# Row sums on VectorE, masks of two tiles on the way back, and a new order of the first tiles

**Trace summary.** The page is one execution under the profiler, slowest core; times in us unless marked ns, Lnnn a source line. Parts: engine busy times, 40 slices in busy tenths (PEclk is TensorE's granted clock), DMA queues, the critical chain, the costliest instruction groups (busy, mean ns, idle before and its releaser), DMA issues. The chain is left out here.

```text
span 806.9 us, 15446 instructions; the slowest of 8 cores (803.1 to 806.9 us)
## 1 busy us (share of the span) xinstructions
PE 612.1 (76%) x4239; PEld 377.3 (47%) x4239; DVE 716.4 (89%) x4083; ACT 360.6 (45%) x1191; POOL 94.3 (12%) x112
## 2 busy tenths in 40 slices
PE   3964566666666666668788879797679799999996
PEld 2423343433443444346556656575335354445453
DVE  5788999999999999989999998979589978977893
ACT  3663455554555556665444444454123132232331
POOL 3330000000000000000000000000143531322211
PEclk9985555555555555555555555555599899999998
DMA  8121111111111211210100100000200000000000
GB/s 247 53 83 37 22 25 37 23 24 36 23 24 22 37 24 22 64 63 15 28 24 25 28 24 15 11 2 1 67 13 14 14 27 14 14 14 13 14 14 27
DMA packets 55476, 25.89 MB, mean 32 GB/s; under 512 B 44644, under 2 KB 45156, under 8 KB 55392
## 3 DMA queue, kind: packets, MB, share of 16 engines
q1 hardware_dynamic: 55392, 24.90, 12.5%
HBM read 19.66 MB, written 5.23 MB: 31 GB/s over the span
## 5 line engine op out<-in xcount | busy, mean ns | idle before, releaser
L638 PE MATMUL edge<-f_R,shift_back 64*64 64x2 f32 x636 | 117.8, 253 | 114.0 <-DVE f_R L598 109.4
L638 PEld LDWEIGHTS edge<-f_R,shift_back 64*64 64x64 f32 x636 | 90.4, 201 | 174.1 <-DVE f_R L598 174.1
L864 DVE TENSOR_TENSOR_SCAN b_N<-codes,b_N 64x33 f16<-64x33 f16 x636 | 136.4, 214 | 9.6 <-ACT codes L947 4.8
L670 ACT ACTIVATE f_u<-edge,big_edge 64x2 f32<-64x2 f32 x318 | 82.0, 258 | 134.8 <-PE edge L638 133.9
L947 ACT ACTIVATE codes<-edge,last_edge 64x2 f16<-64x2 f32 x318 | 83.7, 263 | 111.9 <-PE edge L911 109.4
L1726 PE MATMUL m_gu<-wgu,m_xT 128*128 128x512 f16 (+1 forms) x576 | 121.9, 369 | 2.7 <-DVE m_h L1608 2.2
L898 PE MATMUL b_sums<-b_X,ident 64*64 64x8 f16 (+1 forms) x1343 | 115.6, 193 | 0.0
L598 DVE TENSOR_TENSOR_SCAN f_R<-f_u,f_Dr 64x17 f32<-64x17 f32 x636 | 112.6, 177 | 1.2
L592 DVE TENSOR_TENSOR f_u<-f_R 64x16 f32<-64x16 f32 x636 | 103.0, 162 | 1.6 <-PEq L166 0.9
L898 PEld LDWEIGHTS b_sums<-b_X,ident 64*64 64x64 f16 x1343 | 100.7, 151 | 0.0
L911 PE MATMUL edge<-b_N,shift_on 64*64 64x2 f16 x318 | 66.7, 210 | 39.9 <-DVE b_N L864 34.3
(11 more groups left out here) (188 smaller groups left out, 1032.0 us busy)
## 6 DMA issues: line engine op xcount, KB each, us to landing
p_raw<-in_L_ffn_w_gate_dram SPq DMA_DIRECT2D x11, 256.0 KB, 2.8
p_raw<-in_L_ffn_w_up_dram SPq DMA_DIRECT2D x11, 256.0 KB, 2.8
f_Dr<-table SPq DMA_DIRECT2D x160, 16.0 KB, 1.8
d_xin<-in_x_dram SPq DMA_DIRECT2D x4, 512.0 KB, 7.4
table<-d_s SPq DMA_DIRECT2D x8, 256.0 KB, 2.0
m_craw<-in_ctx_dram SPq DMA_DIRECT2D x2, 1024.0 KB, 6.1
m_xin<-in_x_dram SPq DMA_DIRECT2D x8, 256.0 KB, 2.7
p_raw<-in_L_ffn_w_down_dram SPq DMA_DIRECT2D x8, 256.0 KB, 2.8
```

The lines of the kernel that those rows point to most:

```text
L638: nc.tensor.matmul(edge[:, (s // 2) % 2, 0:2], c["shift_back"][:, :], R[:, r - 1:r + 1, CW], start=True, stop=True).then_inc(shifted, 1)
L670: nc.scalar.activation(u[:, at:at + 2, 0], edge[:, (s // 2) % 2, 0:2], ACT.Identity, bias=c["big_edge"][0:PD, 0:1]).then_inc(placed, 1)
L864: nc.vector.tensor_tensor_scan(N[:, rho, 0:1 + 2 * CW], codes.halves(SLOTS - 1 - done), N[:, (rho + 1) % BODY, 0:1 + 2 * CW], 1.0, ALU.is_ ...
```

**Old kernel.**

| what | value |
|---|---|
| time, median of 2 runs | 807.89 us |
| the profiled execution's own time | 808.73 us |
| its span on the slowest core | 806.9 us (others 803.1 to 806.9) |
| VectorE (DVE) busy | 716.4 us, 89% of the span |
| TensorE (PE) matmuls busy | 612.1 us, 76% |
| ScalarE (ACT) busy | 360.6 us, 45% |
| GpSimd (POOL) busy | 94.3 us, 12% |
| scans of the way back, L864 | 136.4 us, 636 of 214 ns |
| column sums, L898 | 115.6 us, 1343 of 193 ns |
| shift matmuls of the way back, L911 | 66.7 us, 318 of 210 ns |
| placing on the way back, L947 | 83.7 us, 318 of 263 ns |
| weight transposes, L1297 | 62.7 us, 132 of 475 ns |

**Reference program.**

```python
def _align_one(small, large):          # small: ctx_1024, large: layernorm(x)
    D = _pairwise_euclidean(small, large)
    R = _dtw_cost(D)                   # r = d_ij + min(up, left, diag), row by row
    i_idx, j_idx, valid = _backtrack(R, T_small, T_large)
    contrib = small[i_idx] * valid[:, None].astype(small.dtype)
    return jnp.zeros((T_large, d), dtype=small.dtype).at[j_idx].add(contrib)

x = x + vmap(_align_one)(ctx_1024, _layernorm(x))
gate = fp4_linear(_layernorm(x), w_gate)
y = fp4_linear(_layernorm(x), w_up)
x = x + fp4_linear(silu(gate) * y, w_down)   # x: 16 x 512 x 512, hidden 1408
```

**Modification.** The sums over 17 columns go from TensorE's identity matmuls (with a copy by ScalarE) to a reduction on VectorE in a second row position of each chunk. That takes one weight step per chunk away from the way back, and two more weight units are done in coarse steps. On the way back VectorE also makes the masks of the second tile, except for context tile 0, and the context rows are split in 16 pieces instead of 32. GpSimd makes the third tile's masks after the second tile's normalisation; in the first tile's order the gate products stand earlier and the masks later. TensorE turns the first hidden chunk of tile 0 one gate/up pair later in turn 2, and does the last tile's down products of two chunks before it turns the third.

```diff
--- before.py
+++ after.py
@@ -687,7 +687,7 @@
-    LOW = 64
+    LOW = P
     LOWS = NT * D // LOW
     BOXES = range(NT - 1, 0, -1)
@@ -702,7 +702,8 @@
         self.craw, self.cparts = sb("craw", [P, NT, D]), sb("cparts", [P, NT, 2, D], F16)
         self.xin = sb("xin", [P, 2, D])
         self.first, self.last, self.up = sb("first", [P, NT, B]), sb("last", [P, NT, B]), sb("up", [P, 2, NT, B])
-        self.pa, self.path = sb("pa", [P, NT, P]), sb("path", [P, NT, P], F16)
+        self.pa, self.path = sb("pa", [P, NT, P]), sb("path", [P, 2, NT, P], F16)
+        self.pa1 = sb("pa1", [P, NT, P])
         self.c_loaded, self.x_loaded = sem("c_loaded"), [sem(f"x_loaded{n}") for n in range(2)]
         self.first_chi, self.clo, self.part_lo = sem("first_chi"), sem("clo"), sem("part_lo")
         self.boxed, self.shared = sem("boxed"), sem("shared")
@@ -736,13 +737,13 @@
             return nc.vector.tensor_scalar(up[:, 1, :, :], up[:, 1, :, :], KCODE + 1, S - 2, ALU.mult, ALU.add)
         return nc.vector.tensor_tensor(last, up[:, 1, :, :], last, ALU.add)
-    def box(self, k, i):
-
-
-        cols = self.c["columns"][:, 0:P]
+    def box(self, n, k, i):
+
+
+        cols, pa = self.c["columns"][:, n * P:(n + 1) * P], (self.pa, self.pa1)[n][:, i, :]
         if k == 0:
-            return self.nc.vector.tensor_scalar(self.pa[:, i, :], cols, self.first[:, i, 0:1], 1.0, ALU.is_ge, ALU.mult)
-        return self.nc.vector.scalar_tensor_tensor(self.path[:, i, :], cols, self.last[:, i, 0:1], self.pa[:, i, :],
+            return self.nc.vector.tensor_scalar(pa, cols, self.first[:, i, 0:1], 1.0, ALU.is_ge, ALU.mult)
+        return self.nc.vector.scalar_tensor_tensor(self.path[:, n, i, :], cols, self.last[:, i, 0:1], pa,
                                                    ALU.is_le, ALU.mult)
     def low(self, n):
@@ -765,27 +766,27 @@
             if n == 1:
                 dve.wait_ge(self.first_chi, NT * 2)
             self.low(n // 7)
-        elif n < 7:
+        elif 2 <= n < 7:
             self.decode(n - 2, later)
         elif n == 8:
             self.decode(5, later)
-        elif n < 15:
-            k, i = divmod(n - 9, NT - 1)
-            box = self.box(k, self.BOXES[i])
+        elif 9 <= n < 21:
+            (k, x), i = divmod((n - 9) // (NT - 1), 2), (n - 9) % (NT - 1)
+            box = self.box(x, k, self.BOXES[i])
             if k:
                 box.then_inc(self.boxed, 1)
-        elif n - 13 < self.LOWS:
-            self.low(n - 13)
+        elif 0 <= n - 19 < self.LOWS:
+            self.low(n - 19)
     def tensor(self, pe, n, al):
         i, part, half = self.BOXES[n // 4], n // 2 % 2, n % 2
         if n == 0:
-            pe.wait_ge(self.boxed, NT - 1)
+            pe.wait_ge(self.boxed, 2 * (NT - 1))
             pe.wait_ge(self.clo, NT)
         at = slice(half * D // 2, (half + 1) * D // 2)
-        last = self.nc.tensor.matmul(al[:, at], self.path[:, i, :], self.cparts[:, i, part, at], start=(n == 0),
+        last = self.nc.tensor.matmul(al[:, at], self.path[:, 0, i, :], self.cparts[:, i, part, at], start=(n == 0),
                                      stop=False, skip_group_check=True)
         if n == 11:
             last.then_inc(self.shared, 1)
@@ -801,7 +802,7 @@
         self.nc = nc
         self.N = sb("N", [PD, BODY, 2 * (1 + CW)])
-        self.X = sb("X", [PD, 2, CH, 1 + CW])
+        self.X = sb("X", [PD, CH, 1 + CW])
         self.red = sb("red", [PD, SLOTS + BODY])
         self.cleared = es.enter_context(nc.semaphore("path_room_cleared"))
@@ -822,10 +823,9 @@
         return es.enter_context(nc.semaphore("b_" + name))
     N, X, red = room.N, room.X, room.red
-    sums = es.enter_context(nc.psum_tensor("b_sums", [PD, 2, 512], F32))
     cnt = es.enter_context(nc.psum_tensor("b_cnt", [P, 2, NT, B], F32))
-    (row_done, shifted, placed, x_done, summed, sum_done, cnt_ready, cnt_out) = (
-        sem(n) for n in ("row_done", "shifted", "placed", "x_done", "summed", "sum_done", "cnt_ready", "cnt_out"))
+    (row_done, shifted, placed, x_done, sum_done, cnt_ready, cnt_out) = (
+        sem(n) for n in ("row_done", "shifted", "placed", "x_done", "sum_done", "cnt_ready", "cnt_out"))
     skipped = SLOTS - ROWS
     @block.sync
@@ -838,16 +838,21 @@
     def _(dve):
         dve.wait_ge(room.cleared, CLEARED)
-        def counts(chunk):
+        def counts(chunk, step):
             lo = BODY - CH * (chunk % NCH + 1)
             slot = SLOTS - CH * (chunk + 1)
             rows = CH if chunk else CH - skipped
-            if chunk > 1:
-                dve.wait_ge(summed, chunk - 1)
-            nc.vector.scalar_tensor_tensor(X[:, chunk % 2, 0:rows, :], N[:, lo:lo + rows, 0:1 + 2 * CW:2], 0.0,
-                                           gr[:, slot:slot + rows, :], ALU.is_gt, ALU.mult).then_inc(x_done, 1)
+            if step == 0:
+                nc.vector.scalar_tensor_tensor(X[:, 0:rows, :], N[:, lo:lo + rows, 0:1 + 2 * CW:2], 0.0,
+                                               gr[:, slot:slot + rows, :], ALU.is_gt, ALU.mult).then_inc(x_done, 1)
+            else:
+                if chunk == CHUNKS_ - 1:
+                    dve.wait_ge(x_done, CHUNKS_)
+                with nc.allow_low_precision(reason="whole numbers up to 2048"):
+                    nc.vector.tensor_reduce(red[:, slot:slot + rows], X[:, 0:rows, :], AX.X,
+                                            ALU.add).then_inc(sum_done, 1)
         dve.wait_ge(codes_ready, CB)
         for done in range(skipped, SLOTS):
@@ -856,19 +861,17 @@
             if done % 2 == 0:
                 dve.wait_ge(placed, done // 2)
             if q in COUNT_ROWS and chunk:
-                counts(chunk - 1)
+                counts(chunk - 1, COUNT_ROWS.index(q))
             fill.vector(dve, CHUNKS_ + chunk, 2 * q)
-            if chunk >= EARLY_CHUNK and q not in COUNT_ROWS and (chunk > EARLY_CHUNK or q > 1):
-                early.vector(dve, (chunk - EARLY_CHUNK) * (CH - 1) + q - 1 - (q > 0), cnt, cnt_ready, cnt_out)
+            if chunk >= EARLY_CHUNK and q not in COUNT_ROWS:
+                early.vector(dve, (chunk - EARLY_CHUNK) * (CH - 2) + q - (q > 1) - (q > 3) - 3, cnt, cnt_ready, cnt_out)
             dve.wait_ge(row_done, done)
             nc.vector.tensor_tensor_scan(N[:, rho, 0:1 + 2 * CW], codes.halves(SLOTS - 1 - done),
                                          N[:, (rho + 1) % BODY, 0:1 + 2 * CW], 1.0,
                                          ALU.is_lt, ALU.add).then_inc(row_done, 1)
         dve.wait_ge(row_done, SLOTS)
-        counts(CHUNKS_ - 1)
-        dve.wait_ge(x_done, CHUNKS_)
-        with nc.allow_low_precision(reason="whole numbers up to 2048"):
-            nc.vector.tensor_reduce(red[:, 0:CH], X[:, (CHUNKS_ - 1) % 2, :, :], AX.X, ALU.add).then_inc(sum_done, 1)
+        for step in range(2):
+            counts(CHUNKS_ - 1, step)
         dve.wait_ge(cnt_ready, 2)
         nc.vector.tensor_copy(out_counts[:, :, 0:1, :], cnt[:, :, 0:1, :]).then_inc(cnt_out, 1)
         dve.wait_ge(cnt_out, 2)
@@ -885,20 +888,6 @@
                                                start=(cc == CB - 1 and n == 0), stop=(cc == 0),
                                                skip_group_check=True)
             return product
-
-        def add_columns(chunk, part):
-
-
-            rows = CH if chunk else CH - skipped
-            if part == 0:
-                pe.wait_ge(x_done, chunk + 1)
-                if chunk > 1:
-                    pe.wait_ge(sum_done, chunk - 1)
-            for k in range(part * 5, min(part * 5 + 5, 1 + CW)):
-                last = nc.tensor.matmul(sums[:, chunk % 2, 0:rows], c["ident"][0:PD, 0:PD],
-                                        X[:, chunk % 2, 0:rows, k], start=(k == 0), stop=(k == CW))
-            if part == 3:
-                last.then_inc(summed, 1)
         pe.wait_ge(room.cleared, CLEARED)
         for chunk in range(CHUNKS_):
@@ -910,9 +899,6 @@
                     pe.wait_ge(placed, done // 2)
                     nc.tensor.matmul(edge[:, (done // 2) % 2, 0:2], c["shift_on"][:, :],
                                      N[:, rho:rho + 2, 2 * CW], start=True, stop=True).then_inc(shifted, 1)
-                before = chunk - 1 - (pair == 0)
-                if before >= 0:
-                    add_columns(before, (pair - 1) % 4)
                 fill.tensor(pe, CHUNKS_ + chunk, pair)
                 for t in range(NT - 1, 0, -1):
                     step = (chunk - (SLOTS - t * P) // CH - 2) * (CH // 2) + pair
@@ -930,7 +916,6 @@
                         pe.wait_ge(cnt_out, 1)
                         pe.wait_ge(sum_done, CHUNKS_ - 4)
                     count(0, 6 * pair, 6 * pair + 6)
-        add_columns(CHUNKS_ - 2, 3)
         pe.wait_ge(sum_done, CHUNKS_)
         count(0, 24, CB).then_inc(cnt_ready, 1)
@@ -946,22 +931,14 @@
             act.wait_ge(shifted, done // 2 + 1)
```

(75 more changed lines are left out.)

**Predicted.** The prediction took the way back as bound by VectorE's row scans and the loop feeding them through TensorE and ScalarE. Gains of 8, 1.5 and 2 us less 0.7 lost made 11 us off 807.9: 797 us, range 788 to 805.

**After the run.** The kernel now needs 0.56% less time.

| | before | after |
|---|---|---|
| time, median | 808.32 us (8 runs) | 803.48 us (9 runs) |
| ratio, 95% interval | | 0.9944 [0.9933, 0.9954] |
| span of the profiled execution | 806.9 us | 801.6 us |
| last counts copied, mean of 8 cores | 573.25 us | 565.19 us |
| from there to the last tile's leaving, mean of 8 cores | 228.77 us | 232.09 us |

The kernel became 4.8 us faster, 0.6%. The counts came 8.06 us earlier, and the part behind them took 3.32 us of that back.

What follows compares the result with a forecast made beforehand.

Steps and rivals of the forecast that it cites:

- Way back, 8 us: Way back: without column sums and ScalarE's copy, nearly every chunk nears 2.68 us, some 0.1 less over 79 chunks: 8 us gained.
- the last counts, 1.5 us: End of the way back: last counts no longer wait behind sums and the copy, 3.09 us after the one before: 1.5 gained.
- The wait for the normalisation, 2 us gained: With the second tile's masks already made, VectorE's 2.07 us wait behind GpSimd's mask work mostly goes: 2 us gained.
- The end, 0.7 us lost: Very end: third chunk's transposes and a 0.87 us copy stand amid the last products, ScalarE's copies start no sooner: 0.7 lost.
- The strongest way to the other side: Way back: VectorE is the bound, the reduction outcosts the weight step, later weight work collides; 0.1 us more per chunk, near 813.

**Why the prediction was wrong.**

The kernel took 803.48 us, 4.8 less than before; forecast were 797 us and 11 less, in four terms.

The main cause: the change of the way back is worth 8.8 us (made alone, the kernel took 799.33 us for 808.14), and the rest of the change, made alone, costs 5.0 (813.14 us). The largest piece of that cost that the runs isolate is the place of one mask. GpSimd now builds the fourth tile's mask box behind tile 1's low parts (the second of the two f16 parts it is split into), which wait for all of tile 1's quantising, and VectorE waits 5.28 us for it. With TensorE's two moves taken back (the first hidden chunk later in turn 2, the split of the last products), the kernel took 800.99 us with the box ahead of the low parts and 803.52 us with it behind.

In the terms of the prediction, where hand-over stands for the copy of the last counts, between the way back and the feed-forward part:

- *Way back, 8 us, as TensorE's column sums no longer delay the shift, and the last counts, 1.5 us.* Right in mechanism, a little large. Without the sums, and with the 132 weight transposes still in TensorE's queue, VectorE's waits for the placing fell from 11.0 to 2.7 us. The hand-over came 8.06 us earlier on the mean of 8 cores, for the forecast 9.5. On the profiled core the step behind the last scan began 6.65 us earlier (571.12 to 564.47 us), and 0.5 of that had passed before the first scan of the way back (349.44 to 348.94 us): 6.15 us are left, 0.08 per chunk for the forecast 0.1. The last counts gave 1.6. The chunks did not all stop at 2.68 us because VectorE's own weight steps now set the pace: a chunk with two steps of 0.4 us lasted 2.89. What the two weight units moved to coarse steps gave or took was not measured apart.
- *The wait for the normalisation, 2 us gained.* This is the step that failed: "with the second tile's masks already made, VectorE's wait of 2.07 us for the normalisation that queues behind GpSimd's mask work mostly goes: 2 us". The wait went, to 0.68 us, but a wait that ends earlier is a gain only if the next one does not grow. VectorE then waited 1.31 and 0.50 us for the gate products that the new order puts earlier, and 5.28 us for the fourth tile's mask. The prediction read what left GpSimd's queue ahead of that point and not where the displaced work went. The third tile's box moved into the first turn, and the fourth tile's box moved from before the low parts to behind them. From the hand-over to the last tile's leaving it took 3.3 us longer (228.77 to 232.09 on the mean) instead of 1.3 less. With the box ahead and TensorE's two moves taken back it took 227.73 us: of the 2 us, 1.0 is left in that trace.
- *The end, 0.7 us lost, as the third chunk's transposes stand in the middle of the last products.* Wrong in sign for the profiled run: the end took 13.25 us for 13.84. The price in the prediction, the turn in the middle, was there (0.90 us of waiting); the clock outweighed it, with 24 products in 5.34 us at the full clock on 6 of 8 cores, where before all 8 began them at the lower one. In the kernel with the mask moved, where the same products began at the lower clock, the end took 14.94 us (783.37 to 798.31), 1.1 more than before for the forecast 0.7. That kernel took 802.86 us, and 801.32 with the end turned as before. So the end of the whole change came out better than forecast by luck of the clock, which the prediction did not consider.
- *The strongest way to the other side*, that the reduction on VectorE costs more than the weight step it displaces: it did not. The reduction took 0.26 us, as most weight steps do.

A second cost hides behind the first. With the mask late, taking TensorE's two moves back changed nothing (803.52 us for 803.48); with TensorE's moves in place, moving the box alone gave 0.6 us (802.86), less than the spread; both together gave 2.5 (800.99). Of the two moves, the split at the end made 1.5 us with the box ahead, as above. The other one, the first hidden chunk turned later, removed a pause of TensorE of 5.07 us in turn 2 and opened one of 4.35 us ahead of tile 3's transposes. The products behind the pause ran at the lower clock in either place (7.73 us for 24 instead of 5.34; 9.65 for 36 instead of 7.29). Put back with the box ahead, it makes 1.3 us in the trace and 0.3 in the time, less than the spread; its price stays open.

What also stays open: with the box ahead and TensorE's two moves taken back the kernel is 1.7 us slower than with the way back alone (799.33 us), though the part behind the hand-over is shorter (227.73 for 228.36 us). It handed over 1.1 us later on the mean (566.16 for 565.07), but 0.8 of that had passed before the first scan of the way back (348.97 for 348.14), in steps that the two share. From that scan to the hand-over they took 217.19 and 216.94 us, so the second tile's masks made there cost some 0.25 us. These are single executions, and why the first scan comes earlier or later is not shown.

**What to carry to other kernels.**

When work leaves an in-order queue, list what moves up and what moves back in that queue, and follow each piece to the engine that waits for it: here a wait of 2.07 us fell to 0.68 and one of 5.28 opened 15 us later. Time the parts of a change apart before the whole: the two here had opposite signs, +5.0 and -8.8 us. Undo two suspects together as well as one by one: here the late mask hid the cost of TensorE's moves and they hid most of the mask's (0.0 and 0.6 us gained alone, 2.5 together). And a pause of TensorE that goes in one place can open in the next: 5.07 us went, 4.35 came, and the clock fell behind both.

**What the runs showed of the hardware.**

- Pauses of about 3.49 us ahead of the last products were followed by the lower level of TensorE's clock on all 8 cores of the kernel before and of the one with the way back alone, on 2 of 8 after the whole change, on 7 of 8 of the whole change with the way back as before, and on 8 of 8 with the mask moved. The price is 1.69 us for 24 products (7.03 for 5.34), and nothing in the text of those last steps differs between the last three. The Trainium skill, "TensorE: Matmul & The Clock Gate", section "Part 1: The HAM clock gate (the "warmup" mystery)", says that the number of matmuls at the lower clock differs from run to run. In these traces it differed from core to core of one execution; two executions of one kernel were not compared.
- VectorE beside GpSimd's mask box took 1.64 us for an f32 128x512 tensor_tensor (0.69 alone) and 1.29 for a tensor_scalar (0.42). The Trainium skill, "GPSIMD Engine Reference", section "Specifications", says that GpSimd shares SBUF interfaces with VectorE and that they contend where VectorE has two SBUF inputs or a two-port mode; the longer time of the tensor_tensor, which has two inputs, agrees with it, and which mode the tensor_scalar ran in no run shows.
